# Second-half queries of a vision tower's attention: a block of 128 keys and a 4x4 corner instead of two blocks of 69, and the patch embedding's parts two a step

## The chip, the cores and the metric

The kernel runs on one core of a Trainium2 chip. The metric is the device time of one execution in microseconds (us). The kernel before was run three times beside the profiled execution. "Faster" and "slower" are against the median of such runs.

## What is computed

64 images of 224x224 go through one layer of a vision transformer with 192 channels: patch embedding plus a class token (197 tokens an image), attention in four experts of 12 heads with 16 channels each, a gated merge, and a feed-forward part in which every token goes to one of four experts. Cut to the attention:

```python
h = concat([cls_tok, patches @ W_proj.T + b_proj], axis=1)   # 64 x 197 x 192
x = layernorm(h)
for e in range(4):
    q, k, v = x @ wq[e].T, x @ wk[e].T, x @ wv[e].T          # 12 heads of 16
    scores = q @ k.T / sqrt(16)
    mask = (i - j >= 0) & (i - j < 64)                       # query i sees keys i-63 .. i
    outs.append(softmax(where(mask, scores, NEG)) @ v @ wo[e].T)
fused = concat(outs)
h = h + silu(fused @ w_gate.T) * (fused @ w_up.T)
h = h + expert_ffn(layernorm(h))
```

## The kernel before

A loop of 32 iterations takes two images each; the feed-forward part over all tokens follows it. An image's 197 queries are a first half of 128 and a second of 69 (`ROWS`). Because of the window of 64, the 69 last queries (128 to 196) need the keys from 65 on. The kernel before takes for them the 138 keys from 59 (`KW0`, `KWN`), which split into two blocks of 69.

**Values.** `v` holds for each image three slots of 128 partitions: slot 0 the tokens 0 to 127, slot 2 the last 69 tokens, and slot 1 a copy of the tokens 59 to 127 from slot 0, moved to the partitions 0 to 68 by a DMA on SP's queue (L640, semaphore `v_dup`). The projections that fill `v` are `proj` entries of kind "v" (product at L240, high half of the result by ACT at L797, low half by DVE at L876).

**A unit** is three heads (`HU`) of one image and one half of the queries; there are 64 (`UNITS`) per iteration, four of the first half, then four of the second, and so on. A unit goes through these operations:

- `scores` on TensorE: the mask (L684, mask times an identity) and two products with the stacked keys (L689) into one bank of PSUM;
- DVE takes the least of each head (`smin`, L905), ACT the exponential (three instructions at L824) into `p_s`;
- `turn_p` on TensorE (L703): the exponentials are turned (float32 transposes, keys onto partitions). A first-half unit takes three turns of 128x128, a second-half unit six of 69x69, 414 columns of the bank in all;
- ACT copies the turned bank as float16 into `pt` (L815, the high part), DVE subtracts that from the bank (L911, the low part);
- `times_v` on TensorE (`product`, L240): for each head the turned block, high and low, against `v`, in a chain that accumulates. A first-half unit has 6 such products of 128 partitions, a second-half unit 12 of 69.

**The order** is written by hand as a software pipeline of steps. In step s, TensorE issues `scores(s)`, a part of the next images' patch embedding, `turn_p(s - 2)` and `times_v(s - 5)`; ACT issues the copy of unit s - 3 and the exponentials of unit s; DVE the least of unit s and the low part of unit s - 4, and, after each four units, the copy of the output bank (L898) and a reciprocal (L920). Each engine works through its own list in order, and semaphores tie them. A score bank is reused after three units, so is a bank of turned blocks (`turn_p(u)` waits for `pt_lo` of unit u - 3).

**The patch embedding** of the next two images is 24 parts of three products (L258) with 192 columns, four tiles of 6 parts. `patch_at(s)` gives the part of a step: parts 0 to 11 in steps 0 to 11, one step of gap, parts 12 to 23 in steps 13 to 24. The second twelve reuse a bank and wait for `embedded`, which DVE raises after adding the token bias (L325).

From step 41 on, `turn_o` (L738) turns the attention's output six times (three in each expert pair), and `gate_up` (L747) merges it after the last scores. The feed-forward part (`project`, in which L240 multiplies `ht` by `wx_t`) closes each tile of tokens with one product whose contraction has 2 rows: `unscale` [2 x 128] against the bias `bx_t` [2 x 192].

Of the kernel before, what the change touches and what calls it, by code (L numbers as in the profile page):

```python
# [26 lines left out]
TOK = 197  # L27
# [22 lines left out]
KW0 = (0, TOK - 2 * 69)  # L50
KWN = (128, 138)
# [39 lines left out]
def vit_layer(nc, x_t, wp, tok_bias, wqkv, wo, wgu, gate_w, gate_bc, w1, b1, w2, b2, ident, mask_id,  # L91
# [4 lines left out]
    with ExitStack() as ctx:  # L96
# [429 lines left out]
        def proj_psum(n):  # L526
            kind, j = proj[n]
            if kind == "v":
                return bank[n % PB][0:ROWS[j // 4], 0:2 * D]
            return bank[n % PB][:, 0:TP]  # L530

        def proj_target(n, part):
            kind, j = proj[n]
            if kind == "v":
                half, img, _, rows = tile_of(j // 2)
                return v[0:rows, img, 2 * half, 24 * (j % 2):24 * (j % 2) + 24, part * HD:part * HD + HD]
            return (kt if kind == "k" else qt)[:, j, part, :]
# [44 lines left out]
        PATCH_STEP, PATCH_GAP, PATCH_LAG = 0, 1, 1  # L582
# [11 lines left out]
        def patch_at(s):  # L594

            n, half = s - PATCH_STEP, 2 * PATCH_PARTS
            if 0 <= n < half:
                return n
            return n - PATCH_GAP if half <= n - PATCH_GAP < 2 * half else None
# [7 lines left out]
        with nc.Fori(0, STEPS, hint_back_edge=True) as i:  # L607
            with nc.Block(no_gpsimd_drain=True) as block:

                @block.sync  # L610
                def _(sp):
# [25 lines left out]
                    for img in range(PAIR):  # L637

                        sp.wait_ge(S["proj_lo"], v_first + 2 * img + 2)
                        sp.dma_start(v[0:69, img, 1], v[KW0[1]:128, img, 0]).then_inc(S["v_dup"], 16)  # L640
# [7 lines left out]
                def _(pe):  # L648

                    for n, (kind, j) in enumerate(proj):  # L650
                        if n == AT_Z2:
                            turn(pe, z2, "z2_ready", 6, "z2t_mm")
                        if n == AT_LOGITS:
                            pe.wait_ge(S["z2t_lo"], 2)
                            logits()
                        if n == AT_COUNT:
                            count(pe)
                        if n >= PB:
                            pe.wait_ge(S["proj_lo"], n - PB + 1)
                        if kind == "v":  # L660
                            _, _, c0, rows = tile_of(j // 2)
                            w0 = 2 * D * (j % 2)
                            passes = [(zt1[:, zi, c0:c0 + rows], wqkv_s[:, s, 2, blk, w0:w0 + 2 * D])
                                      for s, blk, zi in D_PASSES]
# [29 lines left out]
                    def turn_p(u):  # L694
                        _, half, _, _ = unit_of(u)
                        rows, kn, nk = ROWS[half], KWN[half], (128, 69)[half]
# [5 lines left out]
                        for b in range(HU * kn // nk):  # L702
                            mm = nc.tensor.transpose(bank[T_BANK + u % TR][0:nk, b * nk:b * nk + rows],  # L703
                                                     p_slot(u)[:, b * nk:b * nk + nk],
                                                     ident_s[0:rows, 0:rows])
                        mm.then_inc(S["pt_mm"], 1)

                    def times_v(u):
                        g, half, hh, img = unit_of(u)
                        w = u // 4  # L710
                        rows, nk = ROWS[half], (128, 69)[half]
# [7 lines left out]
                        for j in range(HU):  # L719
                            head = HG * g + HU * hh + j  # L720
                            passes = []
                            for b in range(1 + half):
                                c = ((1 + half) * j + b) * nk
                                passes += [(pt[0:nk, u % PR, s, c:c + rows], v[0:nk, img, half + b, head, :])
                                           for s in range(2)]
                            mm = product(o_bank(rows)[:, img, HU * hh + j, :], passes)
# [25 lines left out]
                    for s in range(PIPE):  # L752
                        if s < UNITS:
                            scores(s)
                        n = patch_at(s)
                        if n is not None:
# [37 lines left out]
                def _(act):  # L794
# [12 lines left out]
                    for s in range(PIPE):  # L807
                        u = s - LAG_HI
                        if 0 <= u < UNITS:
                            half = unit_of(u)[1]  # L810
                            nk, n = (128, 69)[half], HU * KWN[half]
# [3 lines left out]
                            nc.scalar.copy(pt[0:nk, u % PR, 0, 0:n], bank[T_BANK + u % TR][0:nk, 0:n]  # L815
# [56 lines left out]
                def _(dve):  # L872
# [18 lines left out]
                    for s in range(PIPE):  # L891
# [15 lines left out]
                        if 0 <= u < UNITS:  # L907
                            half = unit_of(u)[1]
                            nk, n = (128, 69)[half], HU * KWN[half]
                            dve.wait_ge(S["pt_hi"], u + 1)  # L910
                            nc.vector.tensor_tensor(pt[0:nk, u % PR, 1, 0:n], bank[T_BANK + u % TR][0:nk, 0:n],  # L911
                                                    pt[0:nk, u % PR, 0, 0:n], ALU.subtract
# [9 lines left out]
                        n = patch_at(s - PATCH_LAG)  # L922
                        if n is not None and (n + 1) % (2 * PATCH_PARTS) == 0:
# [372 lines left out]
```

## Time and profile before

| | |
|---|---|
| median of three runs | 4667.61 us (4666.8 to 4669.11) |
| the profiled execution, its own time | 4662.88 us |
| its span | 4661.1 us |
| TensorE matmul / weight load | 4074.0 us (87%) / 3107.1 us (67%) |
| DVE | 3702.9 us (79%) |
| ACT | 3195.5 us (69%) |
| GpSimd (POOL) | 1092.9 us (23%) |
| mean granted clock of TensorE | 0.957 |

How to read it: an engine's busy time is the sum of its instructions' stretches with overlaps counted once. A matmul's own duration is a latency, most of which lies beside its neighbours; what one costs on TensorE is the distance from its start to the next start while the engine does not wait. The trace's timeline gives starts, merges equal neighbours into one row (x6), and says in brackets how long the engine sat idle before a row and what ended that.

### The profile page before, as it was taken

How to read it: one execution, taken by the hardware profiler on the slowest of the kernel's cores; microseconds unless marked ns; L12 is line 12 of the kernel's file. 1: busy time of each engine (PE TensorE's matmuls, PEld its weight loads, DVE VectorE, ACT ScalarE, POOL GpSimd, SP SyncE). 2: the span in 40 equal slices, each digit the busy share in tenths (PEclk: the TensorE clock that was granted, in tenths of full speed). 3: DMA queues.
4: the chain of work that ended last, by engine and by line, in shares of the span. 5: the costliest groups of instructions: out<-in, count | busy, mean ns of one | idle time of the engine just before them, and what ended most of it. 6: DMA issues, size and time to landing. Idle time of an engine off the chain costs nothing. (4 is left out here: it accounts for less than half of the span.)

```text
span 4661.1 us, 129413 instructions
## 1 busy us (share of the span) xinstructions
PE 4074.0 (87%) x47470; PEld 3107.1 (67%) x47470; DVE 3702.9 (79%) x8870; ACT 3195.5 (69%) x9620; POOL 1092.9 (23%) x1496
## 2 busy tenths in 40 slices
PE   4889888888888898888888889888888888895998
PEld 2667666666666676666666667666666666774776
DVE  4888888888888888888888888888888888885665
ACT  3777777777777777777776777777777777772343
POOL 0222222222222222222222222222222222221222
PEclk7999999999999999999999999999999999997999
DMA  5112222111111222211111112222111111224664
GB/s 191 31 49 53 53 53 51 49 49 48 48 30 46 53 53 53 53 50 47 49 49 39 37 50 53 53 53 51 49 49 47 48 31 47 53 53 159 217 221 163
DMA packets 245908, 307.21 MB, mean 66 GB/s; under 512 B 56425, under 2 KB 223891, under 8 KB 235650
## 3 DMA queue, kind: packets, MB, share of 16 engines
q1 hardware_dynamic: 221794, 227.65, 18.8%
q10 hardware_dynamic: 4608, 38.73, 2.6%
q0 software_dynamic: 18912, 32.58, 2.0%
q8 instruction: 412, 6.75, 0.6%
q14 instruction: 182, 1.49, 0.1%
HBM read 127.06 MB, written 43.10 MB: 37 GB/s over the span
## 5 line engine op out<-in xcount | busy, mean ns | idle before, releaser
L824 ACT ACTIVATE p_s<-bank,smin 128x128 f32<-128x128 f32 (+1 forms) x6144 | 1895.4, 406 | 138.5 <-DVE smin L905 120.9
L905 DVE TENSOR_REDUCE smin<-bank 128x3 f32<-128x384 f32 (+1 forms) x2048 | 1155.5, 564 | 193.0 <-PE bank L689 134.4
L703 PE MATMUL bank<-ident_s,p_s 69*69 69x69 f32 (+1 forms) x9216 | 1092.1, 246 | 141.9 <-DVE pt_f L911 113.2
L911 DVE TENSOR_TENSOR pt_f<-bank,pt_f 128x384 f16<-128x384 f32 (+1 forms) x2048 | 1138.5, 558 | 21.9 <-ACT pt_f L815 21.9
L815 ACT CAST pt_f<-bank 128x384 f16<-128x384 f32 (+1 forms) x2048 | 1085.9, 533 | 45.5 <-PE bank L703 45.5
L703 PEld LDWEIGHTS bank<-ident_s,p_s 69*69 69x69 f32 (+1 forms) x9216 | 790.3, 141 | 362.3 <-issue 290.2
L240 PE MATMUL bank<-v_f,pt_f 69*69 69x33 f16 (+1 forms) x18432 | 881.6, 183 | 0.0
L240 PEld LDWEIGHTS bank<-v_f,pt_f 69*69 69x69 f16 (+1 forms) x18432 | 818.6, 110 | 36.9 <-issue 21.1
L684 PE MATMUL bank<-masks_s,mask_id_s 128*128 128x384 f16 (+1 forms) x2048 | 684.0, 334 | 38.9 <-DVE qt_f L876 24.4
L689 PE MATMUL bank<-stacks_f 128*128 128x256 f16 (+3 forms) x4096 | 686.4, 248 | 0.0
L851 POOL TENSOR_TENSOR w_s<-o_raw 128x192 f32<-128x192 f32 (+1 forms) x512 | 306.9, 599 | 1213.2 <-DVE o_raw L898 1213.2
L240 PE MATMUL bank<-zt,wqkv_s 128*128 128x394 f16 x1920 | 417.5, 383 | 170.6 <-PEq L961 164.1
L689 PEld LDWEIGHTS bank<-stacks_f 128*128 128x128 f16 (+1 forms) x4096 | 429.8, 105 | 131.1
L240 PEld LDWEIGHTS bank<-zt,wqkv_s 128*128 128x128 f16 x1920 | 207.9, 111 | 361.3 <-issue 270.7
L857 POOL TENSOR_TENSOR w_s<-w_s,o_rcp 128x192 f32<-128x192 f32 (+1 forms) x512 | 261.2, 510 | 780.3 <-DVE o_rcp L920 777.8
L747 PE MATMUL bank<-wgu_s,qt_f 128*128 128x384 f16 (+1 forms) x2304 | 400.5, 326 | 0.0
L258 PE MATMUL bank<-wp_s,x_s 128*69 128x192 f16 (+1 forms) x2376 | 322.9, 246 | 55.4 <-PEq L398 40.6
L898 DVE COPY o_raw<-bank 128x396 f32<-128x396 f32 (+1 forms) x512 | 286.7, 560 | 34.6 <-PE bank L240 34.6
L747 PEld LDWEIGHTS bank<-wgu_s,qt_f 128*128 128x128 f16 (+1 forms) x2304 | 234.0, 105 | 113.7
L797 ACT ACTIVATE kt_f<-bank 128x394 f16<-128x394 f32 x192 | 95.9, 500 | 306.0 <-PE bank L240 306.0
L833 ACT CAST qt_f<-bank 128x394 f16<-128x394 f32 x192 | 95.8, 499 | 296.7 <-PE bank L738 296.7
L1155 ACT ACTIVATE gel<-bank,b_t 128x384 f32<-128x384 f32 x216 | 125.5, 581 | 229.2 <-PE bank L240 225.1
(116 smaller groups left out, 4448.6 us busy)
## 6 DMA issues: line engine op xcount, KB each, us to landing
stacks_f<-qt_f SPq DMA_DIRECT2D x768, 73.9 KB, 2.1
stacks_f<-kt_f SPq DMA_DIRECT2D x1536, 36.9 KB, 2.1
wx_t<-wx_d SPq DMA_DIRECT2D x36, 1344.0 KB
x_raw<-x_t_dram ACTq DMA_DIRECT2D x32, 1182.0 KB
rec_t<-rec_d SPq DMA_DIRECT2D x36, 678.0 KB, 4.1
v_f<-v_f SPq DMA_DIRECT2D x64, 213.5 KB
rec_d<-fill_s SPq DMA_DIRECT2D x5, 678.0 KB, 4.1
stacks_f<-w_dram SPq DMA_DIRECT2D x2, 1536.0 KB
```

Source lines behind the costliest of these rows:

```text
L240: mm = nc.tensor.matmul(psum, stat, mov, start=(n == 0), stop=(n == len(passes) - 1))
L258: mm = nc.tensor.matmul(patch_psum(tt), *passes[p], start=(p == 0), stop=(p == len(passes) - 1))
L684: nc.tensor.matmul(ps, mask_id_s[:, 0:rows], masks_s[:, m0:m0 + HU * kn], start=True, stop=False)
L689: mm = nc.tensor.matmul(ps[:, j0 * kn:j1 * kn], qst[:, g % QS, two, q0:q0 + rows], kst[:, g % KS, h0 + j0:h0 + j1, k0:k0 + kn], start=Fals ...
L703: mm = nc.tensor.transpose(bank[T_BANK + u % TR][0:nk, b * nk:b * nk + rows], p_slot(u)[:, b * nk:b * nk + nk], ident_s[0:rows, 0:rows])
L747: mm = nc.tensor.matmul(bank[GU_BANKS[tt]][0:rows, 0:2 * D], ot[:, b, zi, c0:c0 + rows], wgu_s[:, s, b, :], start=(b == 0 and s == zi == 0 ...
L815: nc.scalar.copy(pt[0:nk, u % PR, 0, 0:n], bank[T_BANK + u % TR][0:nk, 0:n]).then_inc(S["pt_hi"], 1)
L824: ins = nc.scalar.activation(p_slot(s)[:, j * kn:j * kn + kn], bank[s % SR][0:rows, j * kn:j * kn + kn], ACT.Exp, scale=-1.0, bias=smin[0: ...
L851: nc.gpsimd.tensor_tensor(mine, o_raw[0:rows, w % 2, :, :, 0:HD], o_raw[0:rows, w % 2, :, :, HD:2 * HD], ALU.add).then_inc(S["o_summed"], 1)
L898: nc.vector.tensor_copy(o_raw[0:rows, w % 2], o_bank(rows)).then_inc(S["o_copied"], 1)
L905: nc.vector.tensor_reduce(least, ps, AX_X, ALU.min).then_inc(S["min_ready"], 1)
L911: nc.vector.tensor_tensor(pt[0:nk, u % PR, 1, 0:n], bank[T_BANK + u % TR][0:nk, 0:n], pt[0:nk, u % PR, 0, 0:n], ALU.subtract).then_inc(S[" ...
```

## The change

Three things are changed.

1. A second-half unit takes 132 keys (65 to 196) instead of 138: a block of 128 (69 to 196) and an edge of 4 (65 to 68). Of the edge, only its first four queries see anything, so it is turned and multiplied as a corner of 4x4. The turned columns of a unit are 3 x 69 for the blocks and 3 x 4 for the corners, 219 instead of 414. TensorE's work for it becomes three turns of 69 x 128 with three of 4x4 between them, and for each head a high product of the block, two products of the corner (4 rows, 4 columns of weights, 33 moving columns) and the low product.
2. Slot 2 of `v` holds 128 tokens (69 to 196), so its projection has 128 rows instead of 69, and the copy into slot 1 has 4 rows instead of 69.
3. The patch parts go two in a step: parts 0 to 11 in steps 0 to 5, two steps of gap, parts 12 to 23 in steps 8 to 13.

```diff
-KW0 = (0, TOK - 2 * 69)
-KWN = (128, 138)
+EDGE = 4
+KW0 = (0, TOK - 128 - EDGE)
+KWN = (128, 128 + EDGE)
+PTN = (HU * 128, HU * (TOK - 128 + EDGE))
...
-        PATCH_STEP, PATCH_GAP, PATCH_LAG = 0, 1, 1
+        PATCH_STEP, PATCH_GAP, PATCH_LAG, PATCH_RATE = 0, 2, 1, 2
...
-                        sp.dma_start(v[0:69, img, 1], v[KW0[1]:128, img, 0]).then_inc(S["v_dup"], 16)
+                        sp.dma_start(v[0:EDGE, img, 1], v[KW0[1]:KW0[1] + EDGE, img, 0]).then_inc(S["v_dup"], 16)
...
                         if kind == "v":
-                            _, _, c0, rows = tile_of(j // 2)
+                            _, _, c0, _ = tile_of(j // 2)
+                            c0 += j // 4 * (TOK - 256)
...
-                        for b in range(HU * kn // nk):
-                            mm = nc.tensor.transpose(bank[T_BANK + u % TR][0:nk, b * nk:b * nk + rows],
-                                                     p_slot(u)[:, b * nk:b * nk + nk],
+                        for j in range(HU):
+                            if half:
+                                e0 = HU * rows + EDGE * j
+                                nc.tensor.transpose(turned[0:EDGE, e0:e0 + EDGE],
+                                                    p_slot(u)[0:EDGE, j * kn:j * kn + EDGE],
+                                                    ident_s[0:EDGE, 0:EDGE])
+                            mm = nc.tensor.transpose(turned[:, j * rows:j * rows + rows],
+                                                     p_slot(u)[:, j * kn + kn - 128:j * kn + kn],
                                                      ident_s[0:rows, 0:rows])
...
-                            passes = []
-                            for b in range(1 + half):
-                                c = ((1 + half) * j + b) * nk
-                                passes += [(pt[0:nk, u % PR, s, c:c + rows], v[0:nk, img, half + b, head, :])
-                                           for s in range(2)]
-                            mm = product(o_bank(rows)[:, img, HU * hh + j, :], passes)
+                            o = o_bank(rows)[:, img, HU * hh + j, :]
+                            e0 = HU * rows + EDGE * j
+                            nc.tensor.matmul(o, pt[:, u % PR, 0, j * rows:j * rows + rows],
+                                             v[:, img, 2 * half, head, :], start=True, stop=False)
+                            for hl in range(2 * half):
+                                nc.tensor.matmul(o[0:EDGE], pt[0:EDGE, u % PR, hl, e0:e0 + EDGE],
+                                                 v[0:EDGE, img, 1, head, :], start=False, stop=False)
+                            mm = nc.tensor.matmul(o, pt[:, u % PR, 1, j * rows:j * rows + rows],
+                                                  v[:, img, 2 * half, head, :], start=False, stop=True)
```

ACT's copy and DVE's subtraction take `PTN[half]` columns of all 128 partitions.

TensorE's list at the first turn of a second-half unit (step 6), kernel before; `p_s` are the exponentials, `pt_f` the turned ones:

```order
L684 MATMUL bank<-masks_s,mask_id_s 69x414
L689 MATMUL bank<-stacks_f 69x138
L689 MATMUL bank<-stacks_f 69x276
L258 MATMUL bank<-wp_s,x_s 128x192 x3
L703 MATMUL bank<-ident_s,p_s 69x69 x6
L240 MATMUL bank<-v_f,pt_f 128x33 x6
```

The same place in the change:

```order
L689 MATMUL bank<-masks_s,mask_id_s 69x396
L694 MATMUL bank<-stacks_f 69x132
L694 MATMUL bank<-stacks_f 69x264
L711 MATMUL bank<-ident_s,p_s 4x4
L714 MATMUL bank<-ident_s,p_s 128x69
L711 MATMUL bank<-ident_s,p_s 4x4
L714 MATMUL bank<-ident_s,p_s 128x69
L711 MATMUL bank<-ident_s,p_s 4x4
L714 MATMUL bank<-ident_s,p_s 128x69
```

Six equal turns have become three large and three small ones in turn, and no patch part stands in step 6 any more.

TensorE's list where a second-half unit meets `v` (step 10), kernel before, and what follows it:

```order
L703 MATMUL bank<-ident_s,p_s 128x128 x3
L240 MATMUL bank<-v_f,pt_f 69x33 x12
L684 MATMUL bank<-masks_s,mask_id_s 128x384
L689 MATMUL bank<-stacks_f 128x128
L689 MATMUL bank<-stacks_f 128x256
```

The same place in the change:

```order
L714 MATMUL bank<-ident_s,p_s 128x128 x3
L734 MATMUL bank<-v_f,pt_f 69x33
L737 MATMUL bank<-v_f,pt_f 4x33 x2
L739 MATMUL bank<-v_f,pt_f 69x33
L734 MATMUL bank<-v_f,pt_f 69x33
L737 MATMUL bank<-v_f,pt_f 4x33 x2
L739 MATMUL bank<-v_f,pt_f 69x33
L734 MATMUL bank<-v_f,pt_f 69x33
L737 MATMUL bank<-v_f,pt_f 4x33 x2
L739 MATMUL bank<-v_f,pt_f 69x33
L689 MATMUL bank<-masks_s,mask_id_s 128x384
```

The count of products is 12 as before, but two small ones stand between the two large ones of each head.

TensorE's list at step 0 in the kernel before, then in the change:

```order
L684 MATMUL bank<-masks_s,mask_id_s 128x384
L689 MATMUL bank<-stacks_f 128x256
L689 MATMUL bank<-stacks_f 128x128
L258 MATMUL bank<-wp_s,x_s 128x192 x3
L684 MATMUL bank<-masks_s,mask_id_s 128x384
```

```order
L689 MATMUL bank<-masks_s,mask_id_s 128x384
L694 MATMUL bank<-stacks_f 128x256
L694 MATMUL bank<-stacks_f 128x128
L260 MATMUL bank<-wp_s,x_s 128x192 x6
L689 MATMUL bank<-masks_s,mask_id_s 128x384
```

The six patch products of a step stand where three stood.

## Rows read from the trace of the kernel before

**Rows 1.** The page: span, and busy time of each engine.

```profile
span 4661.1 us, 129413 instructions
...
PE 4074.0 (87%) x47470; PEld 3107.1 (67%) x47470; DVE 3702.9 (79%) x8870; ACT 3195.5 (69%) x9620; POOL 1092.9 (23%) x1496
```

**Rows 2.** Timeline of POOL, two iterations: start, length, operation, [idle before]

```profile
1000.60 4.68 POOL L863 TENSOR_TENSOR x_s<-x_raw,x_s 128x2364 f16<-128x2364 f32 x1 [6.10 <-ACT x_s L802]
...
1129.87 4.68 POOL L863 TENSOR_TENSOR x_s<-x_raw,x_s 128x2364 f16<-128x2364 f32 x1 [6.10 <-ACT x_s L802]
```

**Rows 3.** Timeline of TensorE, an unpatched stretch: steps 34, 38/39 and 42

```profile
1055.79 0.32 PE L684 MATMUL bank<-masks_s,mask_id_s 128*128 128x384 f16 x1
...
1061.48 0.56 PE L703 MATMUL bank<-ident_s,p_s 69*69 69x69 f32 x6 [0.28 <-DVE pt_f L911]
...
1065.66 0.54 PE L738 MATMUL bank<-ident_s,w_s 128*128 128x128 f32 x4
1066.03 0.33 PE L684 MATMUL bank<-masks_s,mask_id_s 128*128 128x384 f16 x1
```

**Rows 4.** Timeline of TensorE, patched steps 7 and 10, and step 13's wait

```profile
1021.17 0.34 PE L684 MATMUL bank<-masks_s,mask_id_s 128*69 128x414 f16 x1
...
1021.53 0.41 PE L258 MATMUL bank<-wp_s,x_s 128*128 128x192 f16 x3
1021.79 0.56 PE L703 MATMUL bank<-ident_s,p_s 69*69 69x69 f32 x6
1022.18 0.31 PE L240 MATMUL bank<-v_f,pt_f 128*128 128x33 f16 x6
1022.34 0.32 PE L684 MATMUL bank<-masks_s,mask_id_s 128*128 128x384 f16 x1
...
1025.52 0.50 PE L703 MATMUL bank<-ident_s,p_s 128*128 128x128 f32 x3
1025.85 0.56 PE L240 MATMUL bank<-v_f,pt_f 69*69 69x33 f16 x12
1026.26 0.32 PE L684 MATMUL bank<-masks_s,mask_id_s 128*128 128x384 f16 x1
...
1029.71 0.44 PE L258 MATMUL bank<-wp_s,x_s 128*69 128x192 f16 x3 [0.43 <-DVE h_next L325]
```

**Rows 5.** Timeline of ACT: the copy of a second-half unit's turned bank

```profile
1062.84 0.52 ACT L815 CAST pt_f<-bank 69x414 f16<-69x414 f32 x1
```

**Rows 6.** Timeline of TensorE: 14 products of 4 moving columns, and the next row

```profile
1010.97 0.49 PE L240 MATMUL bank<-onehot,before_s 128*128 128x4 f16 x14
1011.33 1.83 PE L240 MATMUL bank<-zt,wqkv_s 128*128 128x394 f16 x10
```

**Rows 7.** Timeline of TensorE in the feed-forward part: the product with 2 rows

```profile
4301.49 1.65 PE L240 MATMUL bank<-wx_t,ht 128*128 128x192 f16 x18
4303.07 0.25 PE L240 MATMUL bank<-bx_t,unscale 2*128 2x192 f16 x1
4303.26 1.66 PE L240 MATMUL bank<-wx_t,ht 128*128 128x192 f16 x18
```

**Rows 8.** The same stretch, weight loads

```profile
4303.07 0.09 PEld L240 LDWEIGHTS bank<-bx_t,unscale 2*128 2x128 f16 x1 [0.16 <-issue]
4303.26 1.43 PEld L240 LDWEIGHTS bank<-wx_t,ht 128*128 128x128 f16 x18
```

**Rows 9.** Timeline of TensorE: step 1 of an iteration

```profile
1015.10 0.34 PE L684 MATMUL bank<-masks_s,mask_id_s 128*128 128x384 f16 x1 [0.76 <-DVE qt_f L876]
```

**Rows 10.** Timeline of TensorE: step 62 and the drain of the pipeline

```profile
1091.25 0.34 PE L684 MATMUL bank<-masks_s,mask_id_s 128*69 128x414 f16 x1
...
1094.93 1.62 PE L747 MATMUL bank<-wgu_s,qt_f 128*128 128x384 f16 x9
1096.39 0.54 PE L703 MATMUL bank<-ident_s,p_s 69*69 69x69 f32 x6
...
1098.57 3.08 PE L747 MATMUL bank<-wgu_s,qt_f 128*128 128x384 f16 x18
```

More of the change, by code:

```diff
@@ L528, in proj_psum @@
             if kind == "v":
-                return bank[n % PB][0:ROWS[j // 4], 0:2 * D]
+                return bank[n % PB][:, 0:2 * D]
             return bank[n % PB][:, 0:TP]
@@ L534, in proj_target @@
             if kind == "v":
-                half, img, _, rows = tile_of(j // 2)
-                return v[0:rows, img, 2 * half, 24 * (j % 2):24 * (j % 2) + 24, part * HD:part * HD + HD]
+                half, img, _, _ = tile_of(j // 2)
+                return v[:, img, 2 * half, 24 * (j % 2):24 * (j % 2) + 24, part * HD:part * HD + HD]
             return (kt if kind == "k" else qt)[:, j, part, :]
@@ L594, in patch_at @@
         def patch_at(s):
-            n, half = s - PATCH_STEP, 2 * PATCH_PARTS
+            half = 2 * PATCH_PARTS
+            n = PATCH_RATE * (s - PATCH_STEP)
             if 0 <= n < half:
-                return n
-            return n - PATCH_GAP if half <= n - PATCH_GAP < 2 * half else None
+                return range(n, n + PATCH_RATE)
+            n -= PATCH_RATE * PATCH_GAP
+            return range(n, n + PATCH_RATE) if half <= n < 2 * half else ()
         def turned_at(s):
@@ L660, in _ @@
                         if kind == "v":
-                            _, _, c0, rows = tile_of(j // 2)
+                            _, _, c0, _ = tile_of(j // 2)
+                            c0 += j // 4 * (TOK - 256)
                             w0 = 2 * D * (j % 2)
-                            passes = [(zt1[:, zi, c0:c0 + rows], wqkv_s[:, s, 2, blk, w0:w0 + 2 * D])
+                            passes = [(zt1[:, zi, c0:c0 + 128], wqkv_s[:, s, 2, blk, w0:w0 + 2 * D])
                                       for s, blk, zi in D_PASSES]
@@ L695, in turn_p @@
                         _, half, _, _ = unit_of(u)
-                        rows, kn, nk = ROWS[half], KWN[half], (128, 69)[half]
+                        rows, kn = ROWS[half], KWN[half]
+                        turned = bank[T_BANK + u % TR]
                         pe.wait_ge(S["p_ready"], u + 1)
@@ L710, in times_v @@
                         w = u // 4
-                        rows, nk = ROWS[half], (128, 69)[half]
+                        rows = ROWS[half]
                         pe.wait_ge(S["pt_lo"], u + 1)
@@ L754, in _ @@
                             scores(s)
-                        n = patch_at(s)
-                        if n is not None:
+                        for n in patch_at(s):
                             if n == 0:
@@ L810, in _ @@
                             half = unit_of(u)[1]
-                            nk, n = (128, 69)[half], HU * KWN[half]
+                            n = PTN[half]
                             act.wait_ge(S["pt_mm"], u + 1)
@@ L814, in _ @@
                                 act.wait_ge(S["pv_mm"], u - PR + 1)
-                            nc.scalar.copy(pt[0:nk, u % PR, 0, 0:n], bank[T_BANK + u % TR][0:nk, 0:n]
+                            nc.scalar.copy(pt[:, u % PR, 0, 0:n], bank[T_BANK + u % TR][:, 0:n]
                                            ).then_inc(S["pt_hi"], 1)
@@ L908, in _ @@
                             half = unit_of(u)[1]
-                            nk, n = (128, 69)[half], HU * KWN[half]
+                            n = PTN[half]
                             dve.wait_ge(S["pt_hi"], u + 1)
-                            nc.vector.tensor_tensor(pt[0:nk, u % PR, 1, 0:n], bank[T_BANK + u % TR][0:nk, 0:n],
-                                                    pt[0:nk, u % PR, 0, 0:n], ALU.subtract
+                            nc.vector.tensor_tensor(pt[:, u % PR, 1, 0:n], bank[T_BANK + u % TR][:, 0:n],
+                                                    pt[:, u % PR, 0, 0:n], ALU.subtract
                                                     ).then_inc(S["pt_lo"], 1)
@@ L921, in _ @@
                                                  ).then_inc(S["o_rcp_ready"], 1)
-                        n = patch_at(s - PATCH_LAG)
-                        if n is not None and (n + 1) % (2 * PATCH_PARTS) == 0:
+                        done = [n for n in patch_at(s - PATCH_LAG) if (n + 1) % (2 * PATCH_PARTS) == 0]
+                        for n in done:
                             half = n // (2 * PATCH_PARTS)
```

## The prediction

> **What bounds the kernel now.** I read the page first: TensorE 87%, DVE 79%, ACT 69% busy [rows 1]. No engine is full, so the shares do not name a bound. Next the timeline of POOL, which does one long subtraction per iteration: from 1000.60 to 1129.87 an iteration takes 129.27 us [rows 2], and 32 of them are 4137 us of the 4661. The change touches only the attention in them. The attention's pipeline runs from step 0 to the last product with `v`, which ends where the 18 gate products start, at 1098.57 [rows 10].
>
> Then the timeline of TensorE inside this pipeline, where the distance from start to start prices an operation. In a patched stretch [rows 4] step 7 gives 0.36 us for second-half scores (21.17 to 21.53), 0.26 for a patch part, 0.39 for six turns of 69x69, 0.16 for a first-half unit's six products with `v`; step 10 gives 0.33 for three turns of 128x128 and 0.41 for the twelve products of a second-half unit. First-half scores have 384 columns for 414, so I take 0.33. Without a patch, a step costs TensorE 0.33 + 0.33 + 0.16 = 0.82 us for a first-half unit and 0.36 + 0.39 + 0.41 = 1.16 for a second-half one, eight steps 4 x 0.82 + 4 x 1.16 = 7.92.
>
> What eight unpatched steps really take is in [rows 3]: from 1055.79 (step 34) to 1066.03 (step 42) 10.24 us, less 0.37 for the one `turn_o` in it, 9.87. So TensorE has 1.95 us of slack in eight steps. It waits for DVE's low part, 0.28 us in step 38: the loop from turn over ACT and DVE back to the bank sets the pace there. With a patch part in each step TensorE needs 9.96 and is itself the bound. TensorE is thus within a fifth of being the bound everywhere, and anything that costs it more than 1.95 us in eight steps shows in full.
>
> **The change, part by part.**
>
> *DVE and ACT, less work.* ACT's copy of a second-half unit takes 0.52 us for 414 columns [rows 5]. For 219 it cannot fall by more than the proportion, 0.24; DVE's subtraction saves about as much, and the least and the exponentials lose 18 of 414 columns, 4%. This is worth something only while these two engines set the pace. I cost it at nothing, since TensorE covers it (next points); the rival below prices it.
>
> *TensorE, the sizes alone.* Scores of 396 columns: 0.345. The six products of the large block keep the slot of a 69-wide weight, 0.41 / 12 = 0.034. A small product: fourteen products of 4 moving columns take 0.36 us, 0.026 each [rows 6]. The unit's products with `v` are then 6 x 0.034 + 6 x 0.026 = 0.36. A turn of 69 rows by 128 columns: four turns of `turn_o`, two of 128x128 and two of this shape, take 0.37 (1065.66 to 1066.03 [rows 3]), less 2 x 0.11 leaves 0.07 each. A 4x4 float32 turn I take as two small passes, 0.05. Turns: 3 x 0.12 = 0.36. A second-half unit would cost 1.065 for 1.16, TensorE would need 7.54 in eight steps.
>
> *TensorE, going in and out of small products.* The kernel before has one place where a product with few rows stands between full ones: `bx_t` with 2 rows in the feed-forward part. 18 products of 192 columns and this one take 1.77 us, 1.58 before it and 0.19 behind it [rows 7]. The group of 18 lasts 1.65 and one alone 0.25, so 17 slots are 1.40, a slot is 0.082, and 19 are 1.57. So 0.20 us is lost around one 2-row product, about 0.09 going in and 0.11 coming out. The weight loads say how: the small load starts together with its product at 4303.07, after 0.16 us in which nothing loaded, and the next large load waits again until 4303.26 [rows 8]. Inside a run of full products the loads lie ahead of the products. The Trainium skill, TensorEngine Tiling (Array Packing), section Tiling Modes, states that changing the tiling mode, not just the tile, drains TensorE; by that rule each step from a full product to one of 4 rows and back pays, and this speaks against the change. By that rule the trace's 0.20 us recurs at each excursion, and the trace agrees with it; without it the sum would be that of the first rival.
>
> The change makes six such excursions in every second-half unit: three in the turns (small, large, small, large, small, large, behind scores or patches that are full) and three with `v` (large, two small, large). 32 units x 6 = 192 an iteration, 6144 in all. No row shows a 4x4 excursion. Its bounds: nothing, if it is no more than a small product; 0.30, if a float32 load that lies bare behind the switch is added. I take the nearest row, 0.20. Then turns are 0.36 + 0.60 = 0.96, products with `v` 0.36 + 0.60 = 0.96, and a second-half unit 0.345 + 0.96 + 0.96 = 2.265. Eight steps: 4 x (0.82 + 2.265) = 12.34, well over 9.87: TensorE is the bound in all steps, and ACT's and DVE's savings are hidden behind it.
>
> *Patches two a step.* Same 24 parts, 24 x 0.255 = 6.1 us on TensorE. In steps 0 to 4, where units don't yet meet `v`, a second part fills a gap; behind that it is paid in full either way. The wait of 0.43 us for `h_next` in step 13 [rows 4] falls away, since DVE adds the bias in step 6 and the second half starts in step 8, with a longer TensorE step between.
>
> *The rest.* The `v` projection of the second half keeps 20 products of 384 columns: nothing. The copy into slot 1 keeps its two DMAs on SP with 4 rows for 69; they are issued long before step 9 needs them: nothing, hidden under the projections.
>
> **The sum** for an iteration, on TensorE, with times less 1000:
> - step 1 starts at 15.10 as now, its start waits for a projection's low part [rows 9]. Steps 1 to 5: 0.84 + 1.17 + 1.17 + 1.185 + 1.345 (scores, 0.51 of patches, turns from step 2, products from step 5) = 5.71, so step 6 starts at 20.81;
> - steps 6 to 13: 12.34 + 12 x 0.255 = 15.40, step 14 at 36.21;
> - steps 14 to 61: 6 x 12.34 + 3 x 0.37 of `turn_o` = 75.15, step 62 at 111.36. Now it is at 91.25 [rows 10], so 20.1 later;
> - from step 62 to the last product with `v`: now 7.32 us (91.25 to 98.57). Then two scores 0.69, four second-half turns 3.84, three first-half products 0.48, four second-half ones 3.84, nine gate products 1.46 (94.93 to 96.39 in this stretch by the slot of 0.163): 10.31, 3.0 more.
>
> That is 23.1 us an iteration, 739 in 32. The profiled execution took 4662.9, so it would take 5402. Its time is 4.7 us below the median of the runs, so I forecast 5405. Each 0.01 us of an excursion's price is 6144 x 0.01 = 61 us, by far the largest lever: with 0.13 the time is 4975, with 0.27 5835.
>
> **The rivals.**
>
> *Switching costs nothing for a 4x4 tile; it gets faster.* For it: less work on all three engines, and the 2-row product has a 128-column tile, not one of 32 by 32. Against: the idle loader in [rows 8]. TensorE would need 7.54 us in eight steps, and ACT and DVE set the pace. Their second-half steps shorten by up to 0.24, and I give 0.19 of it, so 9.87 falls to about 9.1: 0.095 a step. Over the 39 steps from 25 on this is 3.7 us, and 0.7 at head and tail. 4.4 x 32 = 141: 4525. It decides below a price of about 0.065 (9.1 - 7.54 over 24 excursions). Chance 0.13.
>
> *Half the price.* Only one direction costs, or the drain of a small tile is short: 0.10 an excursion. Eight steps are 9.94, TensorE just binds. 5405 - 614 = 4790. At 0.08 to 0.09 the time would be about that of today. Chance 0.12.
>
> *The turns cost more than the products.* Their weights are float32 and their load lies bare behind each switch: 0.30 for these 3072 excursions, 0.20 for the others. 5405 + 307 = 5710. Chance 0.05.
>
> *The patches are the loss.* Two parts a step crowd steps 8 to 13 while steps 14 to 24 are free. In the first rival's case alone this matters, by some 1 us an iteration (32 in all), so its range reaches 4490 to 4620.
>
> **How the numbers follow.** The forecast's own case, a price of 0.13 or more, has 0.70, and its own range is 4975 (0.13) to 5835 (0.27). The range 4750 to 5850 holds that, the half price and the bare float32 load. It leaves out the faster case and a price above 0.27, together some 0.2. Slower by over 0.2% (9 us, about what a measurement of this kernel can tell from no change): 0.85. Within 0.2%: 0.02, from the point near 0.09. Faster: 0.13.
>
> **What the profile of the changed kernel would show.** An unpatched eight steps last about 12.3 us instead of 9.87, one iteration 152. From a small turn or product to the large one behind it TensorE's starts lie 0.1 us or more apart, and weight loads start together with their products there, with idle time before them. Three turns and three corners take 0.96 us from start to start, a second-half unit's products with `v` 0.96. ACT and DVE fall in busy share, to near 55% and 64%, and wait for TensorE. ACT's copy of 219 columns is near 0.3 to 0.35 us. The forecast is wrong if small and large products follow each other at 0.03 us; then ACT stays packed and an iteration takes 125 us. It is also wrong if the granted clock falls below 1.0 in the attention, for then each slot grows and not only the switches.

## The result, and the profile after

The change takes 6400.46 us (median of 8 runs, 6387.5 to 6411.9), the kernel before 4666.67 (8 runs, 4664.2 to 4669.1). The ratio is 1.3716, 95% interval [1.3701, 1.3732]: 1734 us slower. The forecast was 5405 with a range of 4750 to 5850. It had the sign and not the size; the loss is 2.35 times the 739 us that it worked out.

The page of the changed kernel: span, busy times, and in the last line TensorE's granted clock in tenths over 40 slices of the span.

```profile
span 6389.7 us, 129413 instructions
...
PE 6011.4 (94%) x47470; PEld 4176.1 (65%) x47470; DVE 3591.0 (56%) x8870; ACT 3148.9 (49%) x9620; POOL 1092.3 (17%) x1496
...
PEclk7656677677576777766666777666677776666899
```

The same last line of the kernel before:

```profile
PEclk7999999999999999999999999999999999997999
```

DVE and ACT fell from 79% and 69% [rows 1] to 56% and 49%: they wait for TensorE, as forecast. The last line is what the forecast did not have: 9 nearly everywhere before (mean clock 0.957), 5 to 7 through the whole loop now (mean 0.704).

The timeline of TensorE at the first place where all six excursions show, step 9: start, length, operation.

```profile
1413.56 0.16 PE L711 MATMUL bank<-ident_s,p_s 4*4 4x4 f32 x1
1413.65 0.28 PE L714 MATMUL bank<-ident_s,p_s 69*128 69x69 f32 x1
1413.86 0.16 PE L711 MATMUL bank<-ident_s,p_s 4*4 4x4 f32 x1
...
1414.38 0.18 PE L734 MATMUL bank<-v_f,pt_f 128*69 128x33 f16 x1
1414.49 0.20 PE L737 MATMUL bank<-v_f,pt_f 4*4 4x33 f16 x2
1414.62 0.21 PE L739 MATMUL bank<-v_f,pt_f 128*69 128x33 f16 x1
1414.67 0.19 PE L734 MATMUL bank<-v_f,pt_f 128*69 128x33 f16 x1
...
1415.28 0.32 PE L689 MATMUL bank<-masks_s,mask_id_s 128*128 128x384 f16 x1
```

A corner and its turn take 0.30 us (13.56 to 13.86), where their sizes alone would be 0.12. A head's products with `v` take 0.29 (14.38 to 14.67) where the sizes give 0.12, and the unit's 0.90 (14.38 to 15.28). The weight loads of the same stretch do what the loads around the 2-row product did [rows 8]: the load of a small operation, and that of the large one behind it, start together with their product. Only a large one behind a large one is loaded ahead: as L734 at 1414.26, whose product starts at 1414.38.

```profile
1413.56 0.08 PEld L711 LDWEIGHTS bank<-ident_s,p_s 4*4 4x4 f32 x1
1413.65 0.14 PEld L714 LDWEIGHTS bank<-ident_s,p_s 69*128 69x128 f32 x1
1413.86 0.08 PEld L711 LDWEIGHTS bank<-ident_s,p_s 4*4 4x4 f32 x1
...
1414.26 0.17 PEld L734 LDWEIGHTS bank<-v_f,pt_f 128*69 128x69 f16 x1
1414.49 0.08 PEld L737 LDWEIGHTS bank<-v_f,pt_f 4*4 4x4 f16 x2
1414.62 0.11 PEld L739 LDWEIGHTS bank<-v_f,pt_f 128*69 128x69 f16 x1
```

So one excursion (from full products to small ones and back) costs 0.17 to 0.18 us at full clock, which is 2.4 GHz; the forecast took 0.20. Now the busy times by stretch for this iteration. The columns are the stretch, its length, busy us (instructions) of TensorE, weight loads, DVE, ACT and POOL, the granted clock, and the DMA share with GB/s. The first is steps 0 to 16, the second 17 to 25, the third the eight steps 26 to 33, the fourth 34 to 45, the fifth the eight steps 48 to 55.

```profile
1400.82:1427.07 26.25, 25.73 (x285) 20.73 (x286) 17.90 (x44) 18.32 (x65) 6.65 (x8) 1.00 0.36 103
1427.07:1445.89 18.82, 18.82 (x161) 13.02 (x156) 10.27 (x23) 11.44 (x40) 2.82 (x5) 0.61 0.19 40
1445.89:1463.63 17.74, 17.74 (x133) 12.25 (x134) 8.93 (x20) 9.47 (x32) 2.21 (x4) 0.50 0.12 26
1463.63:1491.50 27.87, 27.87 (x207) 20.26 (x208) 13.45 (x31) 13.63 (x46) 3.32 (x6) 0.50 0.09 19
1495.10:1507.54 12.44, 12.10 (x135) 8.79 (x134) 8.97 (x21) 9.43 (x33) 2.21 (x4) 1.00 0.08 20
```

Eight steps at full clock, 1495.10 to 1507.54, take 12.44 us, of which 0.34 are waits (one of 0.28 us for DVE's low part): the forecast said 12.34. Eight steps at half of it, 1.2 GHz, 1445.89 to 1463.63, take 17.74. The patch parts end in step 13, at 1422.76. The clock is 1.00 up to 1427.07, 0.61 in the mean of the next 19 us, and 0.50 behind them. TensorE does not idle there: its busy time equals the stretch. What it did before the clock fell were the scores, turns and small products of steps 14 to 18 with their excursions, and no patch products any more.

How long it stays low differs. Here it rises again in step 46 (mean 0.87 from 1492 to 1494), with TensorE still fully busy on the same kinds of operations, and in the iteration behind this one it is 0.50 from 1602.0 to 1721.2. What raises it at one place and not at another no run shows. Iterations take 176 to 185 us here, where the forecast had 152.

The timeline inside the half-speed stretch has one head of the products with `v` 0.40 us where it was 0.29, three turns 0.64 where they were 0.33:

```profile
1446.48 0.85 PE L714 MATMUL bank<-ident_s,p_s 128*128 128x128 f32 x3
1447.12 0.23 PE L734 MATMUL bank<-v_f,pt_f 128*69 128x33 f16 x1
...
1447.52 0.22 PE L734 MATMUL bank<-v_f,pt_f 128*69 128x33 f16 x1
```

### The profile page after: what moved, and what is told of

Same layout as the page of the kernel before. It is cut to its first block and busy times, and to the rows that moved or that the text cites. A ratio compares the mean times of both kernels' runs of the same rounds, so it can differ in the third digit from the quotient of the medians.

```text
span 6389.7 us, 129413 instructions
## 1 busy us (share of the span) xinstructions
PE 6011.4 (94%) x47470; PEld 4176.1 (65%) x47470; DVE 3591.0 (56%) x8870; ACT 3148.9 (49%) x9620; POOL 1092.3 (17%) x1496
## 5 line engine op out<-in xcount | busy, mean ns | idle before, releaser
L714 PE MATMUL bank<-ident_s,p_s 128*128 128x128 f32 (+1 forms) x6144 | 1815.3, 360 | 0.0
L714 PEld LDWEIGHTS bank<-ident_s,p_s 128*128 128x128 f32 (+1 forms) x6144 | 1048.1, 185 | 69.8
L739 PE MATMUL bank<-v_f,pt_f 128*128 128x33 f16 (+1 forms) x6144 | 1019.8, 210 | 0.0
L734 PE MATMUL bank<-v_f,pt_f 128*128 128x33 f16 (+1 forms) x6144 | 995.7, 206 | 0.2
L694 PE MATMUL bank<-stacks_f 128*128 128x256 f16 (+3 forms) x4096 | 952.5, 328 | 0.0
L689 PE MATMUL bank<-masks_s,mask_id_s 128*128 128x384 f16 (+1 forms) x2048 | 914.4, 446 | 30.8 <-DVE qt_f L889 16.4
L828 ACT CAST pt_f<-bank 128x384 f16<-128x384 f32 (+1 forms) x2048 | 850.9, 415 | 144.3 <-PE bank L714 144.3
L734 PEld LDWEIGHTS bank<-v_f,pt_f 128*128 128x128 f16 (+1 forms) x6144 | 825.1, 143 | 0.8 <-issue 0.8
L739 PEld LDWEIGHTS bank<-v_f,pt_f 128*128 128x128 f16 (+1 forms) x6144 | 639.5, 120 | 184.6
L737 PE MATMUL bank<-v_f,pt_f 4*4 4x33 f16 x6144 | 641.3, 181 | 0.0
L711 PEld LDWEIGHTS bank<-ident_s,p_s 4*4 4x4 f32 x3072 | 235.4, 77 | 478.7 <-issue 228.9
L711 PE MATMUL bank<-ident_s,p_s 4*4 4x4 f32 x3072 | 500.5, 163 | 1.1 <-DVE pt_f L924 0.8
```

The costliest lines, as they stand in the source:

```text
L689: nc.tensor.matmul(ps, mask_id_s[:, 0:rows], masks_s[:, m0:m0 + HU * kn], start=True, stop=False)
L694: mm = nc.tensor.matmul(ps[:, j0 * kn:j1 * kn], qst[:, g % QS, two, q0:q0 + rows], kst[:, g % KS, h0 + j0:h0 + j1, k0:k0 + kn], start=Fals ...
L711: nc.tensor.transpose(turned[0:EDGE, e0:e0 + EDGE], p_slot(u)[0:EDGE, j * kn:j * kn + EDGE], ident_s[0:EDGE, 0:EDGE])
L714: mm = nc.tensor.transpose(turned[:, j * rows:j * rows + rows], p_slot(u)[:, j * kn + kn - 128:j * kn + kn], ident_s[0:rows, 0:rows])
L734: nc.tensor.matmul(o, pt[:, u % PR, 0, j * rows:j * rows + rows], v[:, img, 2 * half, head, :], start=True, stop=False)
L737: nc.tensor.matmul(o[0:EDGE], pt[0:EDGE, u % PR, hl, e0:e0 + EDGE], v[0:EDGE, img, 1, head, :], start=False, stop=False)
```

## The experiments

The theory going in: all of the loss comes from the excursions, part as stalls at full clock, part because a clock that was at 2.4 GHz falls to 1.2 when little dense work (long products such as the mask's) is left between them. The rivals: the blocks of 69 x 128 are slow by themselves; each small operation costs, not each excursion; the switches themselves lower the clock, whatever stands between; the patch schedule is the loss.

**e1_no_corner: the small operations left out.** The four edge keys give nothing to the output.

```diff
-                            if half:
-                                e0 = HU * rows + EDGE * j
-                                nc.tensor.transpose(turned[0:EDGE, e0:e0 + EDGE],
-                                                    p_slot(u)[0:EDGE, j * kn:j * kn + EDGE],
-                                                    ident_s[0:EDGE, 0:EDGE])
...
-                            for hl in range(2 * half):
-                                nc.tensor.matmul(o[0:EDGE], pt[0:EDGE, u % PR, hl, e0:e0 + EDGE],
-                                                 v[0:EDGE, img, 1, head, :], start=False, stop=False)
```

Expected: 

> The change with the 4x4 turns and the 4x33 products left out (the four edge keys then give nothing to the output), all else as in the change. Switch theory (all that is lost comes from going in and out of small products, by their stalls and by the clock that falls with them): the clock stays at 1.0 in the attention as before and the time falls below the kernel before, to 4500 to 4550 us. Rival (the blocks of 69x128, with weights of 69 columns and turns, lower the clock or stall by themselves): the clock still falls, over 5000 us.

ACT's copy and DVE's subtraction take 207 columns here for 219. Measured: 4481.02 us, ratio to the kernel before 0.9606 [0.959, 0.9622], mean clock 0.956. That is 19 us below the expected range. Without the nine small operations of a second-half unit (9216 in all) the changed kernel is 1919 us faster and the clock is back. So the large blocks are not at fault, and the aim of the change, fewer turned columns, is sound.

**e2_grouped: the same operations with two excursions a unit.** In the products the three heads form one accumulation group, so that the small ones of all heads can stand together.

```diff
+                        for j in range(HU * half):
+                            e0 = HU * rows + EDGE * j
+                            nc.tensor.transpose(turned[0:EDGE, e0:e0 + EDGE],
+                                                p_slot(u)[0:EDGE, j * kn:j * kn + EDGE],
+                                                ident_s[0:EDGE, 0:EDGE])
                         for j in range(HU):
...
+                        for j in range(HU):
+                            blocks(j, 0)
+                        for j in range(HU * half):
+                            e0 = HU * rows + EDGE * j
+                            for hl in range(2):
+                                nc.tensor.matmul(o_bank(rows)[0:EDGE, img, HU * hh + j, :],
+                                                 pt[0:EDGE, u % PR, hl, e0:e0 + EDGE],
+                                                 v[0:EDGE, img, 1, HG * g + HU * hh + j, :],
+                                                 start=False, stop=False)
+                        for j in range(HU):
+                            mm = blocks(j, 1)
```

Expected: 

> The same operations as the change, in another order: the three 4x4 turns of a unit together ahead of the three large, and the six small products of a unit together between the three high and the three low ones; two excursions a unit instead of six. Switch theory: a second-half unit costs TensorE about 1.45 us for 2.2, eight steps about 9.2, the clock holds, 4550 to 4700 us. Rival (each small operation costs by itself, 0.07 to 0.1 us): near 6400 us.

Measured: 4780.35 us (one run), clock 0.938. 1620 us are gained by order alone, the operations being the same: most of the cost is going in and out, not the small operation. It is still 299 us above e1, which has neither the small operations nor their excursions. It is 80 us above the expected range; its page has the clock at 8 in some slices of the attention:

```profile
PEclk7899989999998989998999899989999899997999
```

**e3_patch1: the change with one patch part a step.**

```diff
-        PATCH_STEP, PATCH_GAP, PATCH_LAG, PATCH_RATE = 0, 2, 1, 2
+        PATCH_STEP, PATCH_GAP, PATCH_LAG, PATCH_RATE = 0, 1, 1, 1
```

Expected: 

> The change with the patch parts one a step as before (gap of one step). At full clock the place of the parts moves less than 1 us an iteration. If the clock falls where little but turns and small products is left, the clock now holds through step 24 rather than step 13, and 32 iterations gain 11 steps of half speed, up to 300 us: 6100 to 6350 us. If the clock does not depend on the patch parts, 6400 within 50 us.

Measured: 6224.19 us (one run), clock 0.746, 176 us below the change. The same work spread over 25 steps instead of 14 gives a higher mean clock, as expected; 30 to 46 of the 176 us are what the schedule costs in kernels with a full clock (e5 to e7 below).

**e4_mask_twice: more work, put between the excursions.**

```diff
-                        nc.tensor.matmul(ps, mask_id_s[:, 0:rows], masks_s[:, m0:m0 + HU * kn],
-                                         start=True, stop=False)
+                        for again in range(2):
+                            nc.tensor.matmul(ps, mask_id_s[:, 0:rows], masks_s[:, m0:m0 + HU * kn],
+                                             start=True, stop=(again == 0))
```

Expected: 

> The change with each unit's mask product issued twice (the second starts the bank anew, same result): 64 more products of 384 or 396 columns an iteration, 0.165 us each at full clock, 338 us in 32 iterations. Theory that the clock fell because the array got too little dense work between the switches: the added dense work keeps it near 1.0, and the kernel gets faster in spite of more work, 5700 to 6000 us. Rival (the switches themselves lower the clock): the clock stays where it was, 6750 to 6950 us.

Measured: 6105.43 us (one run), clock 0.852. A kernel with 2048 more full products is 295 us faster. It misses its range of 5700 to 6000 by 105 us, because the clock came back only in part; two stretches of one iteration:

```profile
1350.00:1390.00 40.00, 39.52 (x418) 28.68 (x418) 26.50 (x61) 27.81 (x96) 6.44 (x13) 1.00 0.16 36
1390.00:1430.00 40.00, 39.79 (x351) 28.03 (x350) 22.38 (x50) 23.86 (x81) 5.54 (x10) 0.77 0.08 18
```

**e10_mask_four: three more mask products a unit.** As e4_mask_twice with `range(4)`.

Expected: 

> The change with each unit's mask product issued four times: 3 x 338 = 1014 us of dense work more at full clock. If dense work between the excursions is what the clock wants, it is now 0.95 or more, and the time is that of the change at full clock plus 1014, 6350 to 6450 us; that makes 5340 to 5440 the price of the change at full clock. If the clock has other causes: 7000 or more.

Measured: 6398.03 us (one run), clock 0.941; windows of one iteration's attention, and a mask group with the row behind it:

```profile
1220.00:1260.00 40.00, 39.98 (x398) 30.20 (x396) 20.61 (x45) 22.70 (x77) 7.76 (x10) 1.00 0.27 75
1260.00:1300.00 40.00, 40.00 (x393) 28.69 (x391) 22.99 (x51) 24.29 (x82) 5.56 (x10) 1.00 0.12 27
1300.00:1340.00 40.00, 40.00 (x399) 28.98 (x398) 23.07 (x53) 23.85 (x81) 5.56 (x10) 1.00 0.07 16
```

```profile
1300.59 0.81 PE L690 MATMUL bank<-masks_s,mask_id_s 128*128 128x384 f16 x4
1301.23 0.33 PE L695 MATMUL bank<-stacks_f 128*128 128x256 f16 x2
```

All 6144 excursions are in it, and in this iteration the clock is 1.00 through 120 us of attention: the switches alone don't lower it. It isn't full everywhere: 0.941 in the mean is under the 0.95 expected, and in another iteration it is 0.50 from 1070 to 1080. Four mask products take 0.64 us, so the three extra ones are 0.48, with 396 columns 0.495. 32 x (32 x 0.48 + 32 x 0.495) = 998 us. 6398 less 998 is 5400 us: an estimate, from this single run, of what the change would take with a full clock; the forecast said 5405. It can be off by some 100 us either way: clock that this run lacks against the 0.957 of the kernel before counts as its time (354 us more at the half, at the 0.299 us each worked out below, are 106), and extra products that fill a wait such as the 0.34 us in eight steps above are not paid.

A second estimate needs no such run. The clock shows two levels, 1.00 and 0.50, so a mean of 0.704 over 6390 us is 3783 us at the half, and 0.957 over 4661 is 401. Eight steps lose 5.30 of 17.74 us there, 0.299 of the time. 3382 x 0.299 is 1011 us for the clock, and leaves 5389.

**e8_turn_corners_only and e9_v_corners_only: three excursions a unit, in one place each.** The first leaves out the 4x33 products, the second the 4x4 turns.

Expected: 

> The change with its 4x4 turns but without the 4x33 products (the edge keys then give nothing to the output): three excursions a unit, float32. Theory of 0.2 us an excursion at full clock: a second-half unit 1.065 - 0.16 + 0.6 = 1.5 us of TensorE, eight steps 9.3, near the pace of ACT and DVE, so 4550 to 4800 us as long as the clock holds; where it falls in part, up to 5300. Rival (the turns hold nearly all of the cost): near 6000.

Expected: 

> The change with its 4x33 products but without the 4x4 turns (so the edge keys' weights are whatever the bank held, and the output of queries 128 to 131 of each image is off): three excursions a unit, float16. If an excursion costs the same in either place, about the 5073 us of the run with the turns' corners alone. If the float32 turns are the dearer (their weight loads lie bare, and turns do little for the clock), 4700 to 4900 us.

Measured: 5072.52 us (clock 0.894) and 5216.36 (0.878), one run each. Both lie between no excursion (4481) and six (6400), and they are not half way: three cost 592 and 735, six cost 1919. The expectation that float32 turns are the dearer missed; the products with `v` cost 144 us more, with a lower clock. The first lies in its range for a clock that falls in part. That six cost 592 us more than both threes together is mostly the clock. By the mean clocks the three kernels spend 681, 878 and 3389 us more at the half than e1, at 0.299 each 204, 262 and 1013 us (an estimate with the change's own price). That leaves 388, 473 and 906 us at full clock, and 388 + 473 is within 45 of 906.

**e5_before_patch2: part 3 of the change alone, on the kernel before.** `patch_at` with two parts a step and two steps of gap, as in the change.

Expected: 

> The kernel before with the patch parts two a step and two steps of gap: part 3 of the change alone. In steps 0 to 4 TensorE has room, the 0.43 us wait for h_next goes, and steps 14 to 24 lose their parts, but in the kernel before DVE and ACT set the pace there: 0 to 1 us an iteration gained, 4635 to 4670 us. Rival (crowded steps 8 to 13 cost more than they give): 4680 to 4720.

Measured: 4695.59 us, ratio 1.0062 [1.0048, 1.0075], 30 us slower: the rival. Steps 6, 13 and 62 in its timeline, whose step 0 starts at 1152.40:

```profile
1159.54 0.34 PE L686 MATMUL bank<-masks_s,mask_id_s 128*69 128x414 f16 x1
...
1169.59 0.35 PE L686 MATMUL bank<-masks_s,mask_id_s 128*69 128x414 f16 x1
...
1231.25 0.34 PE L686 MATMUL bank<-masks_s,mask_id_s 128*69 128x414 f16 x1
```

From step 0 to step 62 it takes 78.85 us; the kernel before 77.65 (step 0 at 1013.60, step 62 at 1091.25 [rows 10]). From step 0 to 6 it takes 7.14, the kernel before 6.43, and from step 6 to 13 10.05 for 8.72 (1020.03 to 1028.75); step 13 gives back the 0.38 of the wait for `h_next`. In steps 14 to 24 almost nothing comes back: with or without a part, a step there takes about what it took (13.68 us for 13.77 from step 14 to 25). 1.2 us in 32 iterations are 38 us. A part a step was mostly hidden; two are not.

**e6_one_mode and e7_one_mode_patch1: the edge without small products.** The exponentials of a second-half unit are laid key by key over its three heads. One turn of 69x69 takes their first 23 keys, and two products of 69 rows take their part of the output against edge values that lie in a block diagonal among zeros.

```diff
+            if unit_of(u)[1]:
+                return p_slot(u).rearrange("p (k h) -> p h k", h=HU)[:, j]
...
+                        for j in range(HU):
+                            sp.dma_start(v[j:HU * EDGE:HU, img, 1, j::HU],
+                                         v[KW0[1]:KW0[1] + EDGE, img, 0, j::HU]).then_inc(S["v_dup"], 16)
...
+                        if half:
+                            nc.tensor.transpose(turned[0:HU * EW, HU * rows:HU * rows + rows],
+                                                p_slot(u)[:, 0:HU * EW], ident_s[0:rows, 0:rows])
...
+                        for hl in range(2 * half):
+                            nc.tensor.matmul(o_bank(rows)[:, img, HU * hh:HU * hh + HU, :],
+                                             pt[0:HU * EW, u % PR, hl, HU * rows:HU * rows + rows],
+                                             v[0:HU * EW, img, 1, h0:h0 + HU, :],
+                                             start=False, stop=False)
```

Expected: 

> The edge without small products: the exponentials of a second-half unit are laid key by key over the three heads, one full-sized turn of 69x69 takes the edge keys of all three heads together, and two products of 69 rows, 69 columns of weights and 99 moving columns, against edge values that stand in a block diagonal with zeros around, take their part of the output. 276 turned columns for 414 and no product below 65 rows and columns. Switch theory: clock and pace as in the run without corners, plus about 0.17 us of TensorE a unit and 57 more columns for ACT and DVE: 4500 to 4560 us, below the kernel before. Rival (turns of 128 columns of weights with a stride of three elements are slow, or ACT's strided writing is): 4600 or more.

Expected: 

> As the one before, with the patch parts one a step as in the kernel before. If two a step is worth what an idle start gives, this is slower by 0 to 1 us an iteration, 0 to 30 us; if crowding costs, it is faster by as much.

Measured: 4584.76 us, ratio 0.9827 [0.9814, 0.984], and with one patch part a step 4538.64, ratio 0.9728 [0.9714, 0.9741]. The first is 25 us above its range and still 81 us faster than the kernel before. The second beats both kernels and computes the whole output. One unit of it at the turns and one at `v`:

```profile
1277.99 0.23 PE L719 MATMUL bank<-ident_s,p_s 69*69 69x69 f32 x1
1278.05 0.50 PE L723 MATMUL bank<-ident_s,p_s 69*128 69x69 f32 x3
1278.57 0.25 PE L740 MATMUL bank<-v_f,pt_f 128*69 128x33 f16 x3
1278.66 0.26 PE L749 MATMUL bank<-v_f,pt_f 69*69 69x99 f16 x2
1278.76 0.25 PE L740 MATMUL bank<-v_f,pt_f 128*69 128x33 f16 x3
1278.86 0.32 PE L699 MATMUL bank<-masks_s,mask_id_s 128*128 128x384 f16 x1
```

The unit's products with `v` take 0.29 us, for 0.41 in the kernel before [rows 4] and 0.90 in the change. Two parts a step cost 46 us here, more than the 30 expected at most.

**e11_grouped_patch1 and e12_no_corner_patch1: one part a step on e2 and e1.**

Expected: 

> Two excursions a unit, patch parts one a step. Two a step cost 30 to 46 us in the kernels with a full clock; here the parts also bring dense work to steps 14 to 24. 4700 to 4750 us, still behind the kernel before.

Expected: 

> No small operations, patch parts one a step (the edge keys give nothing to the output): what 207 turned columns for 414 are worth alone, with the schedule of before. 4481 less 30 to 46 us: 4430 to 4455.

Measured: 4706.92 us, ratio 1.0081 [1.0064, 1.0098], as expected, 73 us below e2. And 4369.65, ratio 0.9367 [0.9352, 0.9383]: 60 us below its range. The step from e1 to e12 is 111 us, and the schedule is not all of it. At the turn of the loop TensorE stands still before the first projection. The waits list this for e1_no_corner, and for e12_no_corner_patch1 behind it (us in total, times, longest):

```profile
PE bank L242 <- issue: 156.4, 18, 8.9
...
PE bank L242 <- PEq L966: 69.0, 13, 5.3
```

```profile
PE bank L242 <- PEq L966: 164.3, 31, 5.4
```

In 18 of 31 turns e1 stands still for 8.7 us instead of 5.3: 225.4 less 164.3, 61 us. The other 50 are near the 30 to 46 of the schedule in the other kernels.

## Why the prediction was right and wrong

**Right: the mechanism and its price at full clock.** The prediction took 0.20 us for an excursion from the one row that shows a product with few rows among full ones [rows 7]. In the change it is 0.17 to 0.18. Eight steps were to last 12.34 us and last 12.44 where the clock is 1.00; with the patch parts, steps 6 to 13 take 14.83 (1407.93 to 1422.76) for 15.40. So the slots come out slightly smaller, and the 0.34 us of waits, which the sum has not, bring the first pair so close. The two estimates of the change at full clock, 5400 and 5389 us, are near the 5405; an agreement to 5 us is luck. The order alone (e2) takes away 1620 of the 1734 us of loss and leaving out the corners (e1) more than all of it. For "switching costs nothing" it had 4525; e1, without the edge's work at all, takes 4481.

**Wrong: the clock.** The step that failed is the sum's use of slots measured at full clock for all 64 steps. It says that the forecast fails "if the granted clock falls below 1.0 in the attention", and gives that neither a price nor a chance. It was the larger part: some 1000 us (5400 to 6400) against 733 at full clock (5400 less 4667, the excursions less what the fewer columns save). Eight steps at 1.2 GHz are 5.3 us longer than at 2.4, and in the iteration shown the clock was 0.50 from 1445.89 to 1491.50. The forecast had TensorE as the bound in all steps and gave no reason for a full clock there; the trace has it fully busy at the lower level. With the same excursions and more mask products between them, the mean clock went from 0.704 over 0.852 to 0.941. The Trainium skill, TensorE: Matmul & The Clock Gate, section Part 1: The HAM clock gate, states that the throttled clock is the default and that activity releases it; these three runs agree, in that added products raised it. That TensorE shows as busy throughout at the half (17.74 of 17.74 us) means that its busy time in the profile doesn't tell the level. The excursions don't lower the clock in this way with three more mask products a unit between them (e10), and neither do scores, turns and products without the excursions (e1). Which property of the small operations and their stalls lowers it stays open.

**Wrong in part: the patches.** The prediction priced their loss only for its first rival, at 1 us an iteration. That is the size found (1.2 in e5, 1.4 in e7 against e6, from 46 us in 32), and near it in each kernel whose clock is as full as before (e2, with 0.938, loses 73 us in all). In the change itself it was also a loss of clock: 176 us in all (e3).

**Right: where the cover is.** DVE and ACT were to fall to 64% and 55% busy at 5400 us; at 6390 they are 56% and 49%. ACT's copy of 219 columns takes 0.347 us, in the forecast 0.3 to 0.35. The wait for `h_next` in step 13 [rows 4] is gone, from 14.8 us in all to 0.7. The signs at the operations came out slightly under their numbers: a unit's products with `v` take 0.90 us for 0.96.

## What to carry to other kernels

Before a block is cut into a large part and a small rest, look at what the rest's rows and columns do to TensorE: a product of 4 rows among full ones costs its neighbours their overlapped weight loads, here 0.17 to 0.20 us each time, and six times a unit when they stand one by one. Grouping them turned 37% slower into 0.8% slower, and padding them to a full-sized product with zeros (276 turned columns instead of 219) into 2.7% faster, both with one patch part a step. When a change adds stalls to TensorE, price the whole stretch at the lower clock too, and give it a chance, above all where the trace has small products and turns in it. And the patch parts, which hid one a step, cost 30 to 46 us when they were put two a step: price such a move as well.

## What was not expected of the hardware

- Added work made a kernel faster: 2048 more products of 384 or 396 columns, 295 us less, by a clock of 0.852 instead of 0.704.
- TensorE can be busy for the whole of a stretch by the profile, 17.74 of 17.74 us, and have its clock at one half.
- The loop's turn costs TensorE 5.3 us in every kernel here but one, e1_no_corner, where it was 8.7 in 18 of 31 turns. Why is open; it and e12_no_corner_patch1 differ in the order of the patch parts alone.
- Three excursions a unit in the products cost 144 us more than three in the float32 turns, one run each; by the estimate above 58 us of it are clock and 85 are not.
- Whether stalls without a switch would lower the clock in the same way wasn't tried, and why it rises and falls where it does is open.
